# Loading x in four pairs of tiles, and moving the layer norm's small steps between engines, in a fused transformer block

**Profile.** How to read it: one execution, slowest core, us unless ns; L and a number is a source line. 1 busy time by engine, 2 the same in 40 slices (tenths; PEclk the granted TensorE clock), 3 DMA queues, 4 the chain that set the end, 5 groups by cost and what they waited for, 6 DMA issues and landing times.

```text
span 182.3 us, 3915 instructions; the slowest of 8 cores (179.4 to 182.3 us)
## 1 busy us (share of the span) xinstructions
PE 162.7 (89%) x1459; PEld 123.8 (68%) x1459; DVE 117.7 (65%) x290; ACT 93.3 (51%) x197; POOL 50.4 (28%) x94
## 2 busy tenths in 40 slices
PE   6287997899866999999999999986899999999992
PEld 6186996787533566565556545553899999999991
DVE  0449988297998886996898678057417555554221
ACT  3255846711374477776877887461744333443211
POOL 7910200000002202331311554400003666654400
PEclk9969999999999999999999999999699999999999
DMA  5999112552597640373683347170003410000003
GB/s 109 275 305 360 30 47 68 151 143 58 137 227 247 120 98 4 100 249 80 169 254 96 107 121 224 65 233 0 0 0 115 136 54 0 4 0 0 0 0 115
DMA packets 13928, 20.52 MB, mean 113 GB/s; under 512 B 5283, under 2 KB 7843, under 8 KB 13779
## 3 DMA queue, kind: packets, MB, share of 16 engines
q1 hardware_dynamic: 13910, 20.28, 39.2%
HBM read 18.14 MB, written 2.10 MB: 111 GB/s over the span
## 4 chain that ended last, share of the span: by engine, by line
PE 71%; DVE 11%; DMA 6%; ACT 5%; issue 4%; SPq 1%; ACTq 0%; DVEq 0%
PE banks L1187 18%; PE banks L1069 10%; PE banks L1088 9%; PE banks L1199 8%; PE banks L1048 8%; DMA early<-in_x_keys 6%; PE banks L1104 4%; PE banks L1071 3%; PE banks L983 3%; PE banks L1113 2%; DVE masked L786 2%; PE banks L971 2%; ACT probs L597 1%; DVE early L757 1%; DVE stats L705 1%
## 5 line engine op out<-in xcount | busy, mean ns | idle before, releaser
L786 DVE CUSTOM_DVE_ANT_0 masked<-banks,mask 128x1024 bf16<-128x1024 f32 (+3 forms) x64 | 45.8, 750 | 10.3 <-PE banks L1048 9.3
L597 ACT ACTIVATE probs<-banks 128x384 f32<-128x384 f32 (+3 forms) x88 | 41.0, 522 | 20.4 <-PE banks L1071 20.4
L1069 PE MATMUL banks<-q_stack,k_stack 115*128 115x512 bf16 (+4 forms) x96 | 31.9, 378 | 1.6 <-issue 0.7
L1048 PE MATMUL banks<-k_stack,q_stack 112*128 112x512 bf16 (+1 forms) x96 | 27.0, 344 | 3.6 <-DVE maxima L786 2.7
L1187 PE MATMUL banks<-xn_hi,up_hi 128*128 128x256 f32 (+1 forms) x88 | 25.2, 287 | 0.0
L1187 PE MATMUL banks<-xn_lo,up_hi 128*128 128x256 f32 (+1 forms) x88 | 25.1, 285 | 0.0
L1187 PE MATMUL banks<-xn_hi,up_lo 128*128 128x256 f32 (+1 forms) x88 | 25.1, 285 | 0.0
L1071 PE MATMUL banks<-hidden,ident 128*128 128x64 bf16 (+1 forms) x96 | 22.7, 236 | 0.0
L1069 PEld LDWEIGHTS banks<-q_stack,k_stack 115*128 115x128 bf16 x96 | 10.0, 104 | 13.9 <-ACT probs L597 6.3
L499 POOL CAST wd_hi<-wd_raw 128x512 fp32r<-128x512 f32 (+1 forms) x8 | 9.7, 1211 | 31.4 <-PE banks L1199 31.4
L1088 PE MATMUL banks<-probs,v_all 128*32 128x256 f32 (+7 forms) x448 | 18.1, 291 | 0.3 <-ACT o_vals L611 0.3
(11 more groups left out here) (116 smaller groups left out, 284.7 us busy)
## 6 DMA issues: line engine op xcount, KB each, us to landing
up_raw<-in_wgu_t SPq DMA_DIRECT2D x10, 512.0 KB, 5.5
wd_raw<-in_wd_t SPq DMA_DIRECT2D x10, 256.0 KB, 3.0
early<-in_x_keys SPq DMA_DIRECT2D x3, 512.0 KB, 11.2
k_stack<-k_rows_dram SPq DMA_DIRECT2D x6, 192.0 KB, 4.2
q_stack<-q_rows_dram SPq DMA_DIRECT2D x6, 192.0 KB, 3.8
w_qkv<-in_wqkv_t SPq DMA_DIRECT2D x1, 1024.0 KB, 14.7
wo<-in_wo_t SPq DMA_DIRECT2D x1, 1024.0 KB, 8.2
k_rows_dram<-k_parts SPq DMA_DIRECT2D x2, 384.0 KB, 3.1
```

Of the source, the lines that this page charges most:

```text
L597: act.activation(probs[:, step % PRING, at:at + cols], ring_ps[i % ERING][:, 0:cols], ACT.Exp, scale=SCALE).then_inc(ring_read, 1)
L786: dve.tensor_tensor_reduce(masked[:, i % MRING, 0:w], max_ps[:, b0:b0 + w], mask[:, SEQ - w:], 1.0, NEG, ALU.add, ALU.max, maxima[:, n % 2 ...
L1048: mm = pe.matmul(max_ps[:, b0 + k0:b0 + k1], stack_of(n)[0:STACK, :, g], k_stack[0:STACK, n, k0:k1], start=True, stop=True)
L1069: pe.matmul(to, k_stack[0:STACKM, n, t * P:(t + 1) * P], stack_of(n)[0:STACKM, h0 * GR:(h0 + hc) * GR, t:], start=True, stop=False)
```

**Timings so far.**

| what | value |
|---|---|
| time, median of 3 runs | 184.3 us |
| the profiled execution: its time, and the span of its slowest core (core 1) | 184.11 us, 182.3 us |
| spans of cores 0 to 7 | 182.2, 182.3, 182.1, 181.5, 181.5, 181.0, 182.0, 179.4 us |
| granted TensorE clock of core 1 and of core 7, mean of the span | 0.981, 0.996 |
| busy share of core 1: PE, DVE, ACT, POOL | 89%, 65%, 51%, 28% |
| chain that ended last: PE, DVE, DMA, ACT | 71%, 11%, 6%, 5% |
| loads of x: 2 of 256 KB, 3 of 512 KB; median to landing | 4.7 us, 11.2 us |

**Reference program.**

```python
def reference(x, Wq, Wk, Wv, Wo, w_gate, w_up, w_down):
    x = x + attention(_layernorm(x), Wq, Wk, Wv, Wo)      # rope on q and k, causal softmax, 4 query heads per key head
    x = x + ffn(_layernorm(x), w_gate, w_up, w_down)      # (silu(h @ gate.T) * (h @ up.T)) @ down.T
    return x

def _layernorm(x, axis=-1, eps=1e-05):
    m = jnp.mean(x, axis=axis, keepdims=True)
    v = jnp.var(x, axis=axis, keepdims=True)
    return (x - m) / jnp.sqrt(v + eps)
```

**Change tried.** x comes in four loads of two tiles. The keys' weights (256 KB) are a load of their own behind the first pair; the first queries' weights (256 KB) come behind all of x. The shift of each tile that ScalarE normalises is computed by GpSimd, and ScalarE normalises all tiles but tile 5. Around the first two tiles the orders of ScalarE, VectorE and TensorE are changed, the first part of the rope's split stands ahead of the last copy on ScalarE, and more idle multiplies stand ahead of the first tiles.

```diff
-X_LOADS = [slice(0, 1), slice(1, 2), slice(2, 4), slice(4, 6), slice(6, 8)]
+X_LOADS = [slice(0, 2), slice(2, 4), slice(4, 6), slice(6, 8)]
-NORM_BY_DVE = (1, 3, 5)
+NORM_BY_DVE = (5,)
+NORM_BY_ACT = [t for t in range(ST) if t not in NORM_BY_DVE]
+ALONE = 2
-        W_PIECES = [slice(0, 2), slice(2, WB)]
+        W_PIECES = [slice(0, 1), slice(1, 2), slice(2, WB)]
...
-            for i in range(3):
-                load_x(i)
-            load_w(0)
-            for i in range(3, len(X_LOADS)):
-                load_x(i)
+            load_x(0)
+            load_w(0)
+            for i in range(1, len(X_LOADS)):
+                load_x(i)
+            load_w(1)
             sp.dma_start(cos[:, :], cos_t).then_inc(tables_in, 16)
             sp.dma_start(sin[:, :], sin_t).then_inc(tables_in, 16)
-            load_w(1)
+            load_w(2)
...  # GpSimd
+            def shift_of(t):
+                pool.wait_ge(rstd_done, t + 1)
+                pool.tensor_scalar(shift[:, t:t + 1], mean_var[:, t, 0:1], rstd[:, t:t + 1], -1.0, ALU.mult, ALU.mult
+                                   ).then_inc(shift_done, 1)
...
-            set_picks()
+            set_k_picks()
+            for t in range(ST):
+                if t in NORM_BY_ACT:
+                    shift_of(t)
+                if t < GH:
+                    set_q_picks(t)
...  # ScalarE
             for t in range(ST):
-                if t + 1 < ST:
+                if ALONE <= t < ST - 1:
                     std_of(t + 1, t + 2)
+                if t == 2:
+                    copy_xn_t(1)
                 if t not in NORM_BY_DVE:
                     normalise(t)
-                if t:
+                if t and t != 2:
                     copy_xn_t(t - 1)
+                if t < ALONE:
+                    std_of(t + 1, t + 2)
+            part(0, 0)
             copy_xn_t(ST - 1)
-            part(0, 0)
...  # VectorE
             for t in range(ST):
-                if t + 1 < ST:
+                if ALONE <= t < ST - 1:
                     key_moments(t + 1)
-                inverse(t, t + 1, t)
+                inverse(t, t + 1, t, False)
                 if t in NORM_BY_DVE:
                     normalise(t)
+                if t < ALONE:
+                    key_moments(t + 1)
...  # TensorE
-            keep_warm(9)
-            for t in range(ST + 1):
+            keep_warm(13)
+            turn_x(0)
+            keep_warm(2)
+            turn_x(1)
+            keys(0)
+            keys(1)
+            for t in range(2, ST + 1):
                 if t < ST:
                     turn_x(t)
-                if t:
+                if t > 2:
                     keys(t - 1)
```

More of the change, by code:

```diff
@@ L225, in build @@
         x_loaded = [sem(f"x_loaded{i}") for i in range(len(X_LOADS))]
-        w_loaded = [sem(f"w_loaded{p}") for p in range(2)]
+        w_loaded = [sem(f"w_loaded{p}") for p in range(3)]
         tables_in = sem("tables_in")
@@ L501, in split_down, with ones_at, set_k_picks @@
                 pool.tensor_tensor(wd_lo[0:r, s, :], raw, wd_hi[0:r, s, :].bitcast(F32), ALU.subtract).then_inc(wd_lo_done, 1)
[L503 to L506, removed]
+            def ones_at(to, base, pattern):
+                pool.affine_select(out=to, in_=to, compare_op=ALU.not_equal, fill=1.0, base=base, pattern=pattern,
+                                   channel_multiplier=1).then_inc(picks_set, 1)
+            full = PARTS * HD
+            def set_k_picks():
                 pool.memset(probs[:, PRING - 2, 0:ST * STACKM // 2], 0.0).then_inc(picks_set, 1)
@@ L510, in set_picks @@
                 pool.wait_ge(picks_set, 2)
-                full = PARTS * HD
                 for r in range(PARTS):
@@ L515, in set_picks, with set_q_picks @@
                 ones_at(pick_k[:, 0, 2 * full:], 0, [[-1, HD]])
[L516 to L520, removed]
+            def set_q_picks(h):
+                for m in range(2):
+                    rows = pick_q[:, h, m, m * full:(m + 1) * full].rearrange("p (d r) -> p d r", r=PARTS)
+                    ones_at(rows, -h * HD, [[-1, HD], [0, PARTS]])
+                ones_at(pick_q[:, h, 2, 2 * full:STACK], -h * HD, [[-1, HD]])
+            def shift_of(t):
+                pool.wait_ge(rstd_done, t + 1)
+                pool.tensor_scalar(shift[:, t:t + 1], mean_var[:, t, 0:1], rstd[:, t:t + 1], -1.0, ALU.mult, ALU.mult
+                                   ).then_inc(shift_done, 1)
             pool.memset(eps[:, :], EPS).then_inc(eps_set, 1)
@@ L549, in normalise @@
             def normalise(t):
-                act.wait_ge(shift_done, t + 1)
+                act.wait_ge(shift_done, NORM_BY_ACT.index(t) + 1)
                 if t >= XN:
@@ L669, in _ @@
                 std_of(ST + a, ST + a + 1)
-            act.wait_ge(shift_done, ST + 1)
+            act.wait_ge(shift_done, len(NORM_BY_ACT) + 1)
             act.activation(xn2[:, 0, :], y_ps[0], ACT.Identity, bias=shift[:, ST:ST + 1], scale=rstd[:, ST:ST + 1]
@@ L711, in inverse @@
                 dve.reciprocal(rstd[:, t0:t1], std[:, t0:t1]).then_inc(rstd_done, 1)
-                dve.wait_ge(rstd_done, i + 1)
                 if shifted:
+                    dve.wait_ge(rstd_done, i + 1)
                     dve.scalar_tensor_tensor(shift[:, t0:t1], mean_var[:, t0:t1, 0], -1.0, rstd[:, t0:t1],
@@ L723, in normalise @@
                     dve.wait_ge(x_turned, t - XN + 1)
+                dve.wait_ge(rstd_done, t + 1)
                 dve.tensor_scalar(xn[:, t % XN, :], x_in[:, t, :], mean_var[:, t, 0:1], rstd[:, t:t + 1],
@@ L922, in _ @@
                 if a == 1:
+                    dve.wait_ge(rstd_done, ST + a + 1)
                     dve.tensor_scalar(xn2[:, a, :], y_ps[a], mean_var[:, ST + a, 0:1], rstd[:, ST + a:ST + a + 1],
@@ L977, in queries @@
                 pe.wait_ge(xn_t_done, t1)
-                pe.wait_ge(w_loaded[0 if c == 0 else 1], 16)
+                pe.wait_ge(w_loaded[1 if c == 0 else 2], 16)
                 if c >= 2:
@@ L989, in values @@
                 pe.wait_ge(xn_t_done, ST)
-                pe.wait_ge(w_loaded[1], 16)
+                pe.wait_ge(w_loaded[2], 16)
                 if t == 4:
```

**Forecast.** Loads of x bound the kernel until 13.85 us, then a chain to the rope; the rope 1.2 us earlier and the split about 0.3 more gave 1.0 to 1.7 us expected gain, hence 182.9 us, range 181.9 to 184.1.

**Effect.** Run time stayed within half a per cent, up by 0.47%.

The changed kernel takes 185.28 us (median of 10 executions, 184.23 to 186.01); the kernel before, run beside it, 184.39 us (median of 10). The ratio is 1.0047, with a 95% interval of 1.0028 to 1.0065. The profiled execution took 185.22 us; the spans of its cores are 181.8, 183.4, 180.6, 181.3, 181.4, 180.1, 182.9 and 183.4 us. Medians are over all executions; the ratios with an interval leave out those in which the cores of a die were held back by a long low clock, and can differ by about 0.1% from the quotient of the medians.

What follows compares the result with a forecast made beforehand.

Steps and rivals of the forecast that it cites:

- Tile 4 lands 0.7 us earlier: Loads of x: with 256 KB taken from ahead of tile 4, it lands near 13.15 us, 0.7 us earlier.
- The rope starts 1.2 us earlier: End of the first stage, on VectorE: the rope starts near 18.3 us instead of 19.51, 1.2 us earlier.
- the keys of tile 3: First stage, before the rope: the keys of tile 3 were forecast to be done near 18.1 us.
- the last square root: ScalarE's order in the first stage: the last square root was forecast at 17.9 us.
- Most of the gain reaches the end: From first stage to kernel end: most of an expected gain of 1.0 to 1.7 us should reach the end.
- The clock fall at 10 to 12 us may be spared some cores: First stage: longer warm-up may spare some cores the fall to 0.50; further gain possible, unsized; full-clock core 2.9 us shorter.
- The way to a slower end: First stage: ScalarE becomes the limit, TensorE at half clock through tiles 2 to 4, rope a microsecond late; 185.2 us; slower 0.10.
- GpSimd's shift: First stage: GpSimd's shifts cost perhaps 0.2 us each but hide under ScalarE's backlog.

**Why the prediction was wrong.**

It forecast 182.9 us, 0.8% faster, within 181.9 to 184.1 us; the kernel became 0.47% slower, 185.28 us. The main cause of the measured outcome is a loss of granted clock in the first head of attention on the cores that end last: they take 12.5 to 12.7 us from the first head's exponentials to the second's, against 11.2 us before. Between the slowest cores of the profiled executions it adds 1.3 us; that core starts the head 0.2 us earlier, and this makes up the whole 1.1 us between the two spans (183.4 and 182.3 us). Idle multiplies that keep TensorE busy there (18 in either kernel, "the fill" below) went with no such fall on any of the eight profiled cores of each kernel; with them the change takes 183.64 us, ratio 0.9964 (0.9944 to 0.9983) to the kernel before, and the kernel before with them 1.0008 (0.9990 to 1.0026). A second cause, a moved load of instructions, goes away in the same run; it is told apart below, but its share is known only roughly.

- **Tile 4 lands 0.7 us earlier, since 256 KB less stand ahead of it.** Right in direction, and more than that: by the landings of the loads the pair with tile 4 came at 11.3 us on the mean of the cores (10.7 to 12.2), and at 12.4 us before (11.5 to 13.8).
- **The rope starts 1.2 us earlier.** This term was mis-sized. The mean start went from 18.5 to 18.2 us, and on the slowest core of each kernel from 19.51 to 19.02 us. The forecast stepped through ScalarE's order alone. On three of eight cores the rope began within 0.1 us of the landing of the sine table (17.9 to 18.3 us), a load with as many bytes ahead of it as before, since the first queries' weights now stand between x and the tables:

```profile
18.19 0.69 DVE L759 TENSOR_TENSOR early<-banks,early 128x512 f32<-128x512 f32 x1 [0.65 <-DMA early<-in_sin_t]
```

  That is core 5 with the change. On the slowest core the clock was at half until 17.5 us: the eight multiplies of tile 2's keys took 2.02 us, those of tile 3's, after it, 1.06 us. So the keys of tile 3 were done at 18.98 us where the forecast had 18.1, and the last square root at 18.91 us where it had 17.9, the latter behind a copy that waited for TensorE:

```profile
18.12 0.60 ACT L573 ACTIVATE xn_t<-banks 128x512 f32<-128x512 f32 x1 [1.00 <-PE banks L984]
18.62 0.29 ACT L562 ACTIVATE std<-mean_var,eps 128x1 f32<-128x1 f32 x1
```

  By the first head's first exponentials the mean gain was 0.2 us (50.5 to 50.3 us).
- **Most of the gain reaches the end.** This is the step that failed. The metric is the slowest of eight cores; the forecast took one core for all, and it put the time behind the first stage at no change. On one chip, the mean core of the kernel before took 181.8 us (standard deviation 0.9 us) and its slowest 183.1 us; for the change with its TensorE instructions brought back to the old number (by wider warm-up multiplies) the mean core took 181.7 us, with a deviation of 1.5 us, and the slowest 183.6 us. The cores did not become slower on the mean, they spread. In sum for the slowest core of the profiled executions of the change and of the kernel before: the first head starts 0.2 us earlier and takes 1.3 us longer, and the rest takes 119.8 us in both, which gives 183.4 against 182.3 us.
- **The clock fall at 10 to 12 us may be spared some cores.** It was, in part: four cores had an early fall of 6.8 us before and none with the change, where five had one of 3.4 us. That no fall would come elsewhere was taken for granted.
- **The way to a slower end (ScalarE as the limit, the rope a microsecond late, 185.2 us).** The time came out close by luck, as the mechanism was another: the rope was earlier on the slowest core, not later. Its condition on the clock was met in part, TensorE being at half clock there through tiles 2 and 3. GpSimd's shift, for which the forecast gave 0.2 us without a measurement, took 0.26 us; the forecast had it hidden, and it held ScalarE for 1.2 us in all.
- **What was not in the forecast at all:** with 12 more matrix multiplies in the records of TensorE (six in the source), a 16 KB packet of instructions goes out 3.9 to 4.8 us earlier on four cores, at 59 us, in the middle of three small stores that the second head waits for. The third then takes 3.4 to 3.8 us instead of 2.0 to 2.6, and the first head 11.6 to 11.9 us instead of 11.2 on these four cores. Twelve tiny multiplies put into the kernel before, with nothing else changed, did the same on five cores and gave a ratio of 1.0031 (1.0003 to 1.0060). Bringing the number of instructions back in the change gave 1.0022 (1.0002 to 1.0043) in place of 1.0047 (1.0028 to 1.0065), with overlapping intervals. So this loss is real, but its share of the 0.47% is not settled; the slowest cores of the profiled execution did not have it. The Trainium skill, page "Runtime: NRT & Kernel Launch", section "Instruction fetch mechanics", says that the sequencer fetches code in blocks of 16 KiB through a DMA queue of its own and that crossing a boundary is "mostly hidden". The trace agrees on the packet's size and its separate queue. The packet is not free here: on each of these four cores, and on the five with the tiny multiplies, the last 8 of the 128 packets of the third store come only behind it, and on the core looked at TensorE then waits 0.7 us for that store; on this the measurement decides.

Why the kernel before mostly avoids the falls is open. TensorE is as thinly used there as in the change (1.12 us of 50 to 52 us on its slowest core, 1.16 on that of the change), and one of its eight cores has the fall too, but it starts its first head earliest and so is not the slowest. In the kernel before, alone, with the twelve tiny multiplies and with the fill, 18 profiled cores had an early fall of 6.8 us; 17 of them reached the first head's exponentials 34.7 to 35.4 us after the clock returned. Eleven of the 18 ran without the fill, and of these only the one at 36.4 us had a fall within its first head (one more began 0.6 us before its end). With the change, with and without the old number of instructions, the distance spreads from 33.7 to 38.9 us, and the five cores at 36.1 to 36.9 us all took 12.5 to 12.8 us. But so did the one at 33.7 us, the slowest, and three cores without any early fall took 12.4 to 12.8 us, so the distance is not the whole explanation. The Trainium skill, page "TensorE: Matmul & The Clock Gate", section "Part 1: The HAM clock gate (the "warmup" mystery)", says that the clock follows how busy TensorE has recently been, and that the window it goes by is free-running, so that the same kernel meets it at another phase each time. The trace agrees as far as it goes: eight cores with one program have their first-head falls at 49.8 to 58.6 us, or none. Seven idle multiplies ahead of the first queries' picks, which put the first head of the kernel before 1.5 us later, brought falls to seven of eight cores, but mostly harmless ones, so the link stays open. So does part of the gap between the two filled kernels (0.9964 against 1.0008): their first heads start at nearly the same time (50.6 and 50.7 us on the mean), and in the change with the fill the four cores that start last have no fall at 127 to 133 us, while the slowest core of the kernel before with the fill has one. In that change the cores with such a fall take 119.7 to 119.8 us from the second head to the end, those without it 118.1 to 118.2 us. Over all executions compared, the mean core took 180.6 us at a clock of 0.988 in the change with the fill, and 181.1 us at 0.982 in the kernel before with it. How much of the gain of the filled change comes from its earlier first stage, and how much from these later falls, no run here separates.

**What to carry to other kernels.**

A gain in an early stage counts only where the slowest core has it: read the start, the middle and the end of every core, not of one, and look at where the clock falls on each before and after. A stretch in which TensorE waits in short pieces, such as the first head here (1.08 to 1.36 us busy of 2), is a place where a core may lose 1.3 us when something elsewhere shifts; 18 idle multiplies there cost 0.4 us of an undisturbed first head, and no profiled core fell there with them, while six ahead of it left five of eight cores with 12.5 us or more. Idle multiplies are instructions too: in these runs each change of their number moved the later code load, which can meet a small transfer that something waits for. Changing their width and not their number brought the load back to its old place.

**What the runs showed of the hardware that was not expected.**

- Twelve idle multiplies at the start of the program made a store 50 us later take 3.4 to 3.8 us instead of about 2, through one 16 KB code packet (0.9 to 1.5 us) in front of the last 8 of its 128 small packets, on each of five cores.
- A clock fall need not cost anything: falls of 3.4 us that began with the first head (within 0.4 us) left it at 11.2 us on six cores of one run, and on five cores of other runs falls of 3.4 us that came 4.6 to 5.1 us into it cost 1.2 to 1.5 us. The six were in the kernel before with its first head put 1.5 us later.
- A fall of 3.4 us between 127 and 134 us goes with 1.6 us more: the two kernels take 119.7 to 119.9 us from the second head to the end on cores with it and 118.1 to 118.2 us on the three cores without it.
- An identical program, the kernel before, shows first heads of 11.2 and 12.7 us on cores of one execution, by the clock alone: on the core of 12.7 us the code packet comes after the stores, which land in 2.0 to 2.2 us.
